# A transformer layer on eight cores: the LayerNorm of the attention output read from PSUM, its residual add on GpSimd, its input loaded ahead, and one wait fewer ahead of the experts

**Profiler page.** How to read it: one execution, slowest core, us unless ns; L and a number is a source line. 1 busy time by engine, 2 the same in 40 slices (tenths; PEclk the granted TensorE clock), 3 DMA queues, 4 the chain that set the end, 5 groups by cost and what they waited for, 6 DMA issues and landing times.

```text
span 5462.5 us, 52551 instructions; the slowest of 8 cores (5445.6 to 5462.5 us)
## 1 busy us (share of the span) xinstructions
PE 4147.7 (76%) x18864; PEld 1933.0 (35%) x18864; DVE 1873.5 (34%) x2478; ACT 1050.7 (19%) x1394; POOL 206.0 (4%) x117
## 2 busy tenths in 40 slices
PE   4677444399999999999246774444999999999991
PEld 2233222244444444444022332222444444444440
DVE  2223222333333333333522232223333333333335
ACT  3223111211111111111132231112111111111111
POOL 0000000000000000000000000000000000000000
PEclk7788666699999999999667886666999999999995
DMA  3000000312222121220330000003122121212203
GB/s 116 31 8 8 31 35 31 127 47 92 63 77 78 62 93 55 84 75 8 111 123 31 8 14 33 31 31 123 62 78 78 62 93 48 91 66 74 81 1 119
DMA packets 125283, 339.02 MB, mean 62 GB/s; under 512 B 6228, under 2 KB 6228, under 8 KB 125032
## 3 DMA queue, kind: packets, MB, share of 16 engines
q1 hardware_dynamic: 125032, 335.65, 18.0%
HBM read 302.07 MB, written 33.55 MB: 61 GB/s over the span
## 4 chain that ended last, share of the span: by engine, by line
PE 75%; DVE 10%; ACT 5%; issue 5%; DMA 4%; DVEq 0%; ACTq 0%; SPq 0%
PE PS L33 75%; DVE st L33 4%; ACT RK L33 3%; DVE RK L33 2%; DMA RK<-x 2%; DVE RA L33 1%; DVE RV L33 1%; ACT RA L33 1%; ACT RV L33 1%; DMA RA<-Wq 1%; DMA RA<-Wk 1%; DMA RA<-Wv 1%; DVE c_buf L33 0%; ACT st L33 0%; DVEq L57 0%
## 5 line engine op out<-in xcount | busy, mean ns | idle before, releaser
L33 PE MATMUL PS<-RQ,RW 128*128 128x512 bf16 x9216 | 2033.2, 382 | 161.4 <-ACT RK L33 84.2
L33 PEld LDWEIGHTS PS<-RQ,RW 128*128 128x128 bf16 x9216 | 904.4, 98 | 1271.5 <-issue 204.1
L33 PE MATMUL PS<-RW,RK 128*128 128x512 bf16 x4608 | 1023.8, 379 | 3.7 <-DVE RK L33 2.7
L33 DVE SCALAR_TENSOR_TENSOR RA<-PS,c_buf,RA 128x1024 f32<-128x1024 f32 x480 | 616.2, 1284 | 1118.4 <-PE PS L33 1117.9
L33 ACT ACTIVATE RK<-PS 128x512 f32<-128x512 f32 x576 | 332.7, 597 | 1788.4 <-PE PS L33 1788.4
L33 PEld LDWEIGHTS PS<-RW,RK 128*128 128x128 bf16 x4608 | 431.1, 97 | 573.2 <-issue 96.6
L33 DVE TENSOR_TENSOR RK<-RK,PS 128x512 bf16<-128x512 f32 x576 | 396.3, 688 | 641.7 <-PE PS L33 641.4
L33 PE MATMUL PS<-identf,RK 128*128 128x128 f32 x256 | 62.1, 424 | 556.1 <-ACT RK L33 556.1
L33 POOL CAST RW<-RV 128x2048 bf16<-128x2048 f32 x108 | 204.8, 1896 | 4979.2 <-PE PS L33 2565.8
L33 PE MATMUL PS<-identb,RA 128*128 128x128 bf16 x640 | 73.4, 293 | 400.5 <-ACT RA L33 201.1
L33 ACT CAST RW<-RV 128x2048 bf16<-128x2048 f32 x108 | 204.8, 1896 | 811.9 <-PE PS L33 748.9
(11 more groups left out here) (70 smaller groups left out, 1655.7 us busy)
## 6 DMA issues: line engine op xcount, KB each, us to landing
RV<-w SPq DMA_DIRECT2D x192, 1024.0 KB, 6.9
RV<-ws SPq DMA_DIRECT2D x24, 1024.0 KB, 7.0
RA<-x SPq DMA_DIRECT2D x32, 512.0 KB, 3.3
RK<-x SPq DMA_DIRECT2D x32, 512.0 KB, 3.2
x1park<-RK SPq DMA_DIRECT2D x32, 512.0 KB, 2.6
RK<-x1park SPq DMA_DIRECT2D x32, 512.0 KB, 4.3
out<-RV SPq DMA_DIRECT2D x32, 512.0 KB, 3.0
RA<-Wq SPq DMA_DIRECT2D x4, 2048.0 KB, 13.3
```

The costliest lines, as they stand in the source:

```text
L33: self._last = getattr(self.e, name)(*a, **k)
```

**Starting point.**

| | us |
|---|---|
| median of 4 runs | 5463.83 |
| the profiled execution's own time | 5464.04 |
| span of its slowest core | 5462.5 |
| PE busy / DVE busy / ACT busy / POOL busy | 4147.7 / 1873.5 / 1050.7 / 206.0 |
| from one block's PSUM copy to the next (609.21 to 642.96) | 33.75 |
| PE idle ahead of one block's transposes (block at 599 us) | 17.28 |
| mean of ACT's 32 reads of an accumulator | 0.193 |
| ACT_TABLE_LOAD, 13 in the whole kernel, mean | 1.283 |

**Task.**

```python
# per sequence x: [2048, 1024] f32
xn = layernorm(x)
q, k, v = xn @ Wq.T + bq, xn @ Wk.T + bk, xn @ Wv.T + bv
w   = softmax(q @ k.T / 32)               # over keys
att = w.T @ v                             # einsum('bqk,bqd->bkd')
x1  = x + layernorm(att)
xt  = layernorm(x1)
c   = gate(xt)                            # softmax of 16 logits, best 2 of 4 groups, top 4
y   = sum_e c[:, e] * ((silu(xt @ w1[e]) * (xt @ w3[e])) @ w2[e])
y  += (silu(xt @ ws1) * (xt @ ws3)) @ ws2 # shared expert
out = x1 + layernorm(y)
```

**Patch.** The PSUM copy goes. ScalarE squares the attention output straight from PSUM and sums it, VectorE sums the same banks behind it and takes the variance as the mean of squares less the squared mean, and ScalarE applies the LayerNorm from PSUM. x is loaded into `x1t` as soon as the block two before has released the slot, and GpSimd adds the normalised block to it. The bf16 copies of the transposed block move from VectorE to ScalarE. TensorE's wait for the finished gate ahead of the experts is taken out. An unused option of the LayerNorm helper and a column of ones that only it reads are added as well.

```diff
                     pp = (kb % 2) * 2
 
                     def a3_d(q, b=b, kb=kb):
-                        q.wait(mget(f"b{b}k{kb}aln"))
+                        q.wait(mget(f"b{b}k{kb - 2}park"))
+                        q.wait(mget(f"b{b}k{kb - 2}xn2ln"))
+                        q.wait(mget(f"b{b}k{kb - 2}x1v1"))
+                        if kb < 2:
+                            q.wait(mget(f"b{b}q{QB - 1}mm"))
+                            if b > 0:
+                                q.wait(mget(f"b{b - 1}ffn_v_done"))
                         mput(f"b{b}k{kb}xr",
                              q.dma(x1t[:, (kb % 2) * D:(kb % 2 + 1) * D],
                                    x_in[b, kb * P:(kb + 1) * P, :],
...
-                    def a3_cp(s, b=b, kb=kb, pp=pp):
+                    def a3_sq(s, b=b, kb=kb, pp=pp):
+                        c0 = (4 + kb % 2) * 4
                         s.wait(mget(f"b{b}k{kb}mm"))
-                        s.wait(mget(f"b{b}k{kb - 2}park"))
-                        s.wait(mget(f"b{b}k{kb - 2}xn2ln"))
-                        s.wait(mget(f"b{b}k{kb - 2}xrread"))
+                        s.wait(mget(f"b{b}k{kb - 2}x1add"))
+                        s.wait(mget(f"b{b}k{kb - 2}x1v1"))
                         if kb < 2 and b > 0:
                             s.wait(mget(f"b{b - 1}t{TT - 2 + kb}outadd"))
-                        s.copy(x1t[:, (kb % 2) * D:(kb % 2 + 1) * D], bank(pp, 2))
-                        mput(f"b{b}k{kb}acp", s.mark())
-                    pr.on("s", a3_cp)
-
-                    emit_ln(f"b{b}k{kb}a", x1t[:, (kb % 2) * D:(kb % 2 + 1) * D],
-                            lnt[:, (kb % 2) * D:(kb % 2 + 1) * D],
-                            slot=4 + kb % 2,
-                            sq_ap=lnt[:, (kb % 2) * D:(kb % 2 + 1) * D],
-                            pre_v=[f"b{b}k{kb}acp",
-                                   (f"b{b}k{kb - 2}x1add" if kb >= 2 else
-                                    f"b{b - 1}t{TT - 2 + kb}outadd")],
-                            pre_s=[])
-
-                    def ren2(b=b, kb=kb):
-                        mput(f"b{b}k{kb}lnev", mget(f"b{b}k{kb}aln"))
-                    ren2()
-
-                    def a3_v2(v, b=b, kb=kb):
-                        v.wait(mget(f"b{b}k{kb}lnev"))
-                        v.wait(mget(f"b{b}k{kb}xr"))
+                        s.activation(lnt[:, (kb % 2) * D:(kb % 2 + 1) * D],
+                                     bank(pp, 2), AF.Square,
+                                     accum_out=st[:, c0 + 1:c0 + 2])
+                        mput(f"b{b}k{kb}asq", s.mark())
+                    pr.on("s", a3_sq)
+
+                    def a3_av(v, b=b, kb=kb, pp=pp):
+                        c0 = (4 + kb % 2) * 4
+                        negm = st[:, c0:c0 + 1]
+                        veps = st[:, c0 + 1:c0 + 2]
+                        rstd = st[:, c0 + 2:c0 + 3]
+                        mrstd = st[:, c0 + 3:c0 + 4]
+                        v.wait(mget(f"b{b}k{kb}asq"))
+                        v.reduce_sum(negm, bank(pp, 2), axis=AX.X)
+                        v.wait(v.mark())
+                        v.tensor_scalar_mul(negm, negm, -1.0 / D)
+                        v.wait(v.mark())
+                        v.tensor_tensor(out=rstd, in0=negm, in1=negm, op=ALU.mult)
+                        v.wait(v.mark())
+                        v.tensor_scalar(out=veps, in0=veps, scalar1=1.0 / D,
+                                        scalar2=EPS, op0=ALU.mult, op1=ALU.add)
+                        v.wait(v.mark())
+                        v.tensor_tensor(out=veps, in0=veps, in1=rstd, op=ALU.subtract)
+                        mput(f"b{b}k{kb}avs", v.mark())
+                    pr.on("v", a3_av)
+                    def a3_as(s, b=b, kb=kb):
+                        c0 = (4 + kb % 2) * 4
+                        s.wait(mget(f"b{b}k{kb}avs"))
+                        s.activation(st[:, c0 + 2:c0 + 3], st[:, c0 + 1:c0 + 2],
+                                     AF.Sqrt)
+                        mput(f"b{b}k{kb}asr", s.mark())
+                    pr.on("s", a3_as)
+
+                    def a3_av2(v, b=b, kb=kb):
+                        c0 = (4 + kb % 2) * 4
+                        v.wait(mget(f"b{b}k{kb}asr"))
+                        v.reciprocal(st[:, c0 + 2:c0 + 3], st[:, c0 + 2:c0 + 3])
+                        v.wait(v.mark())
+                        v.tensor_tensor(out=st[:, c0 + 3:c0 + 4], in0=st[:, c0:c0 + 1],
+                                        in1=st[:, c0 + 2:c0 + 3], op=ALU.mult)
+                        mput(f"b{b}k{kb}av2", v.mark())
+                    pr.on("v", a3_av2)
+
+                    def a3_aap(s, b=b, kb=kb, pp=pp):
+                        c0 = (4 + kb % 2) * 4
+                        s.wait(mget(f"b{b}k{kb}av2"))
+                        s.activation(lnt[:, (kb % 2) * D:(kb % 2 + 1) * D],
+                                     bank(pp, 2), AF.Identity,
+                                     bias=st[:, c0 + 3:c0 + 4],
+                                     scale=st[:, c0 + 2:c0 + 3])
+                        mput(f"b{b}k{kb}lnev", s.mark())
+                    pr.on("s", a3_aap)
+
+                    def a3_v2(g, b=b, kb=kb):
+                        g.wait(mget(f"b{b}k{kb}lnev"))
+                        g.wait(mget(f"b{b}k{kb}xr"))
                         sl = (kb % 2) * D
-                        v.tensor_tensor(out=x1t[:, sl:sl + D], in0=x1t[:, sl:sl + D],
+                        g.tensor_tensor(out=x1t[:, sl:sl + D], in0=x1t[:, sl:sl + D],
                                         in1=lnt[:, sl:sl + D], op=ALU.add)
-                        mput(f"b{b}k{kb}x1add", v.mark())
-                    pr.on("v", a3_v2)
+                        mput(f"b{b}k{kb}x1add", g.mark())
+                    pr.on("g", a3_v2)
...
                     def a3_sv(s, b=b, kb=kb):
                         s.wait(mget(f"b{b}k{kb}gtr"))
                         s.wait(mget(f"b{b}k{kb - 2}gmm"))
+                        if kb == 0 and b > 0:
+                            s.wait(mget(f"b{b - 1}ffn_mm_done"))
                         sl = (kb % 2) * D
                         s.copy(xfTt[:, sl:sl + 512], bank(4))
                         s.copy(xfTt[:, sl + 512:sl + D], bank(5))
                         mput(f"b{b}k{kb}gevf", s.mark())
+                        dst = xn2T[:, 0:DS * S].rearrange("p (a t) -> p a t", a=DS)
+                        s.copy(dst[:, 0:4, kb * P:(kb + 1) * P],
+                               bank(4).rearrange("p (a t) -> p a t", a=4))
+                        s.copy(dst[:, 4:8, kb * P:(kb + 1) * P],
+                               bank(5).rearrange("p (a t) -> p a t", a=4))
+                        mput(f"b{b}k{kb}gevac", s.mark())
...
-
-                    if A3LVL < 5:
-                        continue
-
-                    def a3_vv(v, b=b, kb=kb):
...
-                        v.tensor_copy(dst[:, 0:4, kb * P:(kb + 1) * P],
-                                      bank(4).rearrange("p (a t) -> p a t", a=4))
-                        v.wait(v.mark())
-                        v.tensor_copy(dst[:, 4:8, kb * P:(kb + 1) * P],
-                                      bank(5).rearrange("p (a t) -> p a t", a=4))
-                        mput(f"b{b}k{kb}gevac", v.mark())
-                    pr.on("v", a3_vv)
...
@@ -889,7 +930,6 @@
                     t.wait(mget(f"b{b}k{QB - 1}glog"))
                     t.wait(mget(f"b{b}k{QB - 1}gevac"))
                     t.wait(mget(f"b{b}k{QB - 1}gevf"))
-                    t.wait(mget(f"b{b}gatedone"))
                     for k in range(NU + 1):
                         e, ch = k // TC, k % TC
                         par = e % 2
```

More of the change, by code:

```diff
@@ L141, in build @@
         ones = ent(nc.sbuf_tensor("ones", [1, P], F32))
+        onescol = ent(nc.sbuf_tensor("onescol", [P, 1], F32))
         gwT = ent(nc.sbuf_tensor("gwT", [P, DS * NEXP], F32))
@@ L213, in bankb, with emit_ln @@
             return PS[:, i * 512:(i + w) * 512].bitcast(BF16)
-        def emit_ln(key, src_ap, dst_ap, slot, sq_ap, pre_v=None, pre_s=None):
+        def emit_ln(key, src_ap, dst_ap, slot, sq_ap, pre_v=None, pre_s=None,
+                    eng="v"):
             c0 = slot * 4
@@ L236, in vb @@
                 mput(key + "vs", v.mark())
-            pr.on("v", vb)
+            pr.on(eng, vb)
             def sb(s):
@@ L246, in vb2 @@
                 v.wait(mget(key + "sq"))
-                v.reciprocal(rstd, rstd)
+                if eng == "v":
+                    v.reciprocal(rstd, rstd)
+                else:
+                    v.tensor_tensor(out=rstd, in0=onescol[:], in1=rstd,
+                                    op=ALU.divide)
                 v.wait(v.mark())
@@ L250, in vb2 @@
                 mput(key + "v2", v.mark())
-            pr.on("v", vb2)
+            pr.on(eng, vb2)
             def sb2(s):
@@ L270, in ph0_g @@
             g.memset(ones[:], 1.0)
```

(16 more changed lines are left out.)

**After the run.** New time over old: 0.9853, so faster.

| | |
|---|---|
| ratio of the times, after to before | 0.9853 (95% interval 0.9836 to 0.987) |
| before | 5463.83 us median |
| after, by that ratio | 5383 us, 80 us less |
| predicted | 5367 us, range 5335 to 5395 |

The ratio is the figure to read. In some executions all cores of a die run at a lower granted clock, before and after the change alike; these are left out of every ratio and difference here. The four executions after that count took 5374.28 to 5397.66 us.

A forecast was written before the change was run, and what follows sets the result against it. The prediction took the block loop as a serial chain with nothing overlapping: 3.1, 0.7 and 0.2 us saved, 1.0 lost, net 3.0 a block, 32 x 3.0 = 96 us, giving 5367 us, range 5335 to 5395.

The forecast's parts named there:

- The sum for a block: Block loop: all gains less the GpSimd add's cost, net 3.0 us off each of 32 blocks, 96 us in all.
- load off the chain: Block loop, between apply and residual add: with x already there, the add starts about 0.1 us behind; 3.1 us saved.
- first LayerNorm, with a square in place of copy and square pass: Block loop, copy to apply: VectorE's square pass goes, two small operations come, the copy becomes a square; 0.7 us saved.
- apply from PSUM: Block loop, first LayerNorm's apply: reading PSUM saves perhaps 0.2 us a block.
- add on GpSimd, with its handovers: Block loop, residual add: 1.9 to 2.3 us against 1.23 on VectorE, handovers 0.1; 1.0 us lost.
- bf16 copies on ScalarE: Block loop, copies of the transposed block: they fit under the gate product, so no time is counted.
- The gate wait: Ahead of the experts: removing 38.4 us of wait per sequence brings 0 to 1 us either way; SiLU follows six casts.
- The way it could have been slower: Block loop: Square and Sqrt reload tables (82 us), GpSimd add takes about 4 us (60 more): 5510 us; slower chance 0.04.

**Why the prediction was right.**

**The main cause.** The kernel became 1.5% faster because x is loaded a block ahead. The block loop is one chain of steps: TensorE, ScalarE, VectorE and the DMA work one after the other, TensorE idle for over 17 us in 33. In it the load stood between the LayerNorm's apply and the residual add, since it had to wait for the slot that held the copied attention output. With the slot free from the start, the add begins 1.4 us behind the apply's start instead of 4.7 (means of 32 blocks). Holding the load back again, all else as changed, took the kernel from 5374 to 5484 us, above the 5462 us of the kernel before. The statistics taken straight from PSUM are what frees the slot.

**The sum for a block.** The forecast was 3.0 us less; it was 2.74, by these terms, read from the traces as means over 32 blocks. Only the load and the add were also put back alone in a run:

| | forecast | measured |
|---|---|---|
| load off the chain | -3.1 | -3.3 on average, -3.1 in the block shown |
| first LayerNorm, with a square in place of copy and square pass | -0.7 | -0.84 |
| apply from PSUM | -0.2 | 1.20 against 1.24 us, inside the first term |
| add on GpSimd, with its handovers | +1.0 | +1.11 |
| bf16 copies on ScalarE | 0 | 0: the gate product starts 3.4 us behind the transposes, and the next attention product 3.4 us behind the gate product, before and after |
| attention product | 0 | +0.3 |

The block that the forecast read its load from has the shortest such wait of the 32: 3.2 us from the apply's end to the add, against 3.5 in the mean. That is why the load gave a little more than forecast. Part of the closeness is luck: the load and the first LayerNorm gave some 0.3 us a block more than forecast, and the attention product took 0.3 back.

Times 32 it is 88 us, which the second chip's 5462.4 less 5373.9 us bears out. The first chip's ratio gives 80 us; there a pair of neighbouring cores took some 25 us longer than the rest in two of the four executions that count (5396.0 and 5387.0 us against 5362 to 5368 in one of them, at a granted clock of 0.862 against 0.867), and the slowest core is the time. Why is open.

**GpSimd's price.** The estimate of 1.9 to 2.3 us for the add was scaled from a cast of one input; it takes 2.34 us against VectorE's 1.23, or 1.91 times as long. The Trainium skill, GPSIMD Engine Reference, section Elementwise — side-by-side cycle accounting, states a ratio of 1.96 for an f32 add of two tiles at 2048 elements; the trace agrees at 1024, and no run here shows the reason it gives. VectorE had nothing else to do at that point (with the add on GpSimd it sits idle for 3.94 us ahead of its next reduction), so the move only made the chain longer: with the add back on VectorE, the kernel took 5322 us instead of 5374, of which about 35 us are the add and most of the rest TensorE's clock.

**The gate wait.** The forecast gave 0 to 1 us for taking out TensorE's wait for the gate, and that was right. It was the step at which the profile misleads most: the rows show 38.4 us of that wait in each sequence. But the next thing TensorE needs, the first SiLU, came behind six casts on ScalarE, 47 us after the last gate product. Taking the wait out let 32 products run early and gave them back as a wait of 33.86 us. Putting the wait back changed nothing (ratio 0.984 both ways). With three of the six casts moved behind the SiLU the same wait was worth 27 us by the traces and 29 by the times (5347 against 5376 us, few executions of each).

**The step that was missing.** The forecast took the attention product's time as fixed. The 32 matmuls of a block took 9.36 us on average before (8.29 to 9.97) and 9.64 after, though TensorE's idle time ahead of the transposes became shorter. The two traces are of different chips; over all eight cores the averages are 9.0 to 9.4 us before and 9.3 to 9.7 after. All of them begin at 1.2 GHz and end at 2.4, and what differs is how far in the clock rises: 5.0 to 5.4 us in nearly every block of the changed kernel, and anywhere from 2.5 to 5.9 us before. It took back 9 us; on the second chip the forecast's 96 us were 8 us too many. The Trainium skill, TensorE: Matmul & The Clock Gate, section The HAM clock gate, has the array's clock at 1.2 GHz when it has been idle and at 2.4 GHz when it has been busy; the stretches agree with that (0.50 ahead, 1.00 behind).

**The way it could have been slower**, with Square and Sqrt each reloading the activation table and a GpSimd add of 4 us, did not happen: the trace after has 13 loads of activation tables of 1.283 us, as before, so Square and Sqrt alternate without any, and the add takes 2.34 us.

**What to carry to other kernels.**

Where a loop is one serial chain across engines, look for the step that waits for a buffer and not for data: freeing that buffer took 3.3 us off each block here, more than the whole gain. Moving an operation to an idle engine pays only if the engine it leaves had something else to do on the path; otherwise the slower engine's price is simply added, 1.1 us a block. Before counting a wait as a gain, find what the waiting engine needs next and when that will be there: 77 us of waiting on the gate were worth nothing with six casts in front of the SiLU, and 27 to 29 us with three.

**What the runs showed of the hardware.**

- The attention product's time changed with the length of the whole block, through the point at which the clock rises, and not in one direction. With blocks of 30.66 us the rise came alike nearly every time (9.64 us on average); with blocks of 29 us, the product took 8.6 and 9.7 us by turns; in blocks of 33.4 us it wandered between 8.29 and 9.97; and in blocks of 34.1 us, with the load held back, it took 9.78 on average. So moving the add back, which shortens the chain by 1.1 us, was worth 1.67 us a block, and the whole change, which shortens it by 3.0, was worth 2.7. What sets the point within a block was not tried.
- The two table loads around the gate's exponential take 1.28 us each, and the next operation starts at once behind each of them (in the kernel before, load at 1035.63, exponential at 1036.92, load at 1037.36, cast at 1038.65).
